# Three of four output projections as three fp32r products, with the parts of context and weights made on POOL and ACT

**Trace summary.** How to read it: one execution, slowest core, us unless ns; L and a number is a source line. 1 busy time by engine, 2 the same in 40 slices (tenths; PEclk the granted TensorE clock), 3 DMA queues, 4 the chain that set the end, 5 groups by cost and what they waited for, 6 DMA issues and landing times.

```text
span 127.1 us, 2148 instructions
## 1 busy us (share of the span) xinstructions
PE 120.0 (94%) x808; PEld 88.5 (70%) x808; DVE 76.6 (60%) x148; ACT 56.8 (45%) x104; POOL 32.7 (26%) x46
## 2 busy tenths in 40 slices
PE   6979999999989989899999999999999999999990
PEld 6856776667655445585687887877878888878760
DVE  2978995678665333749983955575455552255342
ACT  4488343855782856996083457710121011101100
POOL 1125541055225190019999700000000000000000
PEclk9999999999999999999999999999999999999999
DMA  2899980000000000000000000000210000000004
GB/s 68 229 313 391 391 313 3 0 5 0 0 5 3 0 0 5 0 0 0 0 0 5 0 0 0 0 0 0 110 55 5 0 0 0 0 0 0 3 0 165
DMA packets 5209, 6.57 MB, mean 52 GB/s; under 512 B 720, under 2 KB 3152, under 8 KB 5200
## 3 DMA queue, kind: packets, MB, share of 16 engines
q1 hardware_dynamic: 5056, 6.44, 14.7%
q10 hardware_dynamic: 144, 0.00, 0.1%
HBM read 5.40 MB, written 1.05 MB: 51 GB/s over the span
## 4 chain that ended last, share of the span: by engine, by line
PE 80%; DVE 5%; DMA 4%; ACT 4%; SPq 2%; issue 1%; POOL 1%; DVEq 0%; ACTq 0%; POOLq 0%
PE r_banks L216 12%; PE r_banks L218 12%; PE r_banks L217 12%; PE x_bank L216 6%; PE x_bank L218 6%; PE x_bank L217 6%; PE x_bank L253 4%; PE r_banks L297 4%; DMA x<-in_x_t 4%; PE r_banks L281 3%; PE v_bank L320 3%; DVE top L672 3%; PE x_bank L326 3%; ACT prob L490 2%; PE y_bank L264 2%; PE x_bank L334 2%
## 5 line engine op out<-in xcount | busy, mean ns | idle before, releaser
L216 PE MATMUL r_banks<-h_h,w_h 128*128 128x512 f32 x64 | 25.9, 405 | 0.3 <-DVE h_l L699 0.3
L531 ACT ACTIVATE gate<-r_banks 128x512 f32<-128x512 f32 x16 | 9.4, 597 | 37.1 <-PE r_banks L218 37.1
L218 PE MATMUL r_banks<-h_h,w_l 128*128 128x512 f32 x64 | 25.3, 395 | 0.0
L217 PE MATMUL r_banks<-h_l,w_h 128*128 128x512 f32 x64 | 25.2, 393 | 0.0
L708 DVE TENSOR_TENSOR act<-r_banks,gate 128x512 f32<-128x512 f32 x16 | 11.0, 690 | 21.9 <-PE r_banks L218 16.7
L810 POOL TENSOR_TENSOR w_l<-w_s,w_h 128x512 fp32r<-128x512 f32 x12 | 16.6, 1399 | 24.2 <-ACT w_h L459 24.2
L216 PEld LDWEIGHTS r_banks<-h_h,w_h 128*128 128x128 f32 x64 | 12.0, 188 | 3.7 <-issue 1.0
L712 DVE TENSOR_TENSOR act_l<-act,act_h 128x512 fp32r<-128x512 f32 x16 | 14.0, 873 | 0.5
L218 PEld LDWEIGHTS r_banks<-h_h,w_l 128*128 128x128 f32 x64 | 12.0, 188 | 3.1
L217 PEld LDWEIGHTS r_banks<-h_l,w_h 128*128 128x128 f32 x64 | 12.0, 188 | 3.0 <-issue 0.2
L672 DVE TENSOR_REDUCE top<-r_banks 128x8 f32<-128x1024 f32 x8 | 9.8, 1222 | 5.2 <-PE r_banks L281 4.9
(11 more groups left out here) (108 smaller groups left out, 169.5 us busy)
## 6 DMA issues: line engine op xcount, KB each, us to landing
w_s<-in_weights SPq DMA_DIRECT2D x13, 256.0 KB, 6.4
x<-in_x_t SPq DMA_DIRECT2D x3, 256.0 KB, 5.5
out_t<-x SPq DMA_DIRECT2D x3, 256.0 KB, 2.1
tw_s<-in_tw SPq DMA_DIRECT2D x2, 256.0 KB, 4.1
wqkv_s<-in_wqkv SPq DMA_DIRECT2D x1, 320.0 KB, 5.0
x<-in_x_t SPq DMA_DIRECT2D x2, 128.0 KB, 2.8
out_t<-x SPq DMA_DIRECT2D x2, 128.0 KB, 1.9
ident<-in_consts SPq DMA_DIRECT2D x1, 64.0 KB, 5.0
```

Of the source, the lines that this page charges most:

```text
L216: pe.matmul(dst, wh, xh, start=first, stop=False)
L217: pe.matmul(dst, wh, xl, start=False, stop=False)
L218: return pe.matmul(dst, wl, xh, start=False, stop=last)
L531: nc.scalar.activation(gate[:, n % 2, :], r_banks[:, n % 2, :], ACT.Silu).then_inc(g_free, 1)
```

**Timings so far.**

- time, median of 3 (lowest to highest): 129.1 us (129.02 to 129.12)
- the profiled execution's own time: 129.14 us
- its span on the core: 127.1 us
- PE busy: 120.0 us, 94% of the span
- DVE busy: 76.6 us, 60%
- ACT busy: 56.8 us, 45%
- POOL busy: 32.7 us, 26%
- PE's share of the chain that ended last: 80%
- TensorE clock granted: 9 tenths or more in all 40 slices

**Reference program.**

```python
attn = jax.nn.softmax(scores, axis=-1)
ctx = jnp.einsum('bkgst,bktd->bkgsd', attn, v)
ctx = ctx.reshape(b, NQ, s, HD).transpose(0, 2, 1, 3).reshape(b, s, NQ * HD)
x = res + ctx @ Wo.T
res = x
h = ada_rms(x, time_emb, ln2_w, ln2_tw)
mlp = jax.nn.silu(h @ Wg.T) * (h @ Wu.T) @ Wd.T
return res + mlp
```

**Patch.** Three of the four projections, all but the first (`h` = 0, `m` = 0), go through `out_project_cut`: six fp32r matmuls instead of two in fp32. ACT cuts chunk 0 of the weights in step 0 and POOL makes its rest. POOL also cuts the context of each sequence with two operations of 128x256, a copy and a subtraction, into `h2_h` and `h2_l`, which the MLP's input takes later: sequence 0 in step 3, 1 in step 4, 2 and 3 in step 5, 4 to 7 behind the steps. PE waits for all four cuts of a half before its projection.

```diff
+            def out_project_cut(dst, h, m, done):
+                for k in range(KT):
+                    r = slice(k * D + m * P, k * D + (m + 1) * P)
+                    mm = three_pass(dst[:, :], w_h[:, 0, r], w_l[:, 0, r], h2_h[:, k, half(h)], h2_l[:, k, half(h)],
+                                    first=k == 0, last=k == KT - 1)
                 mm.then_inc(done, 1)
...
                 if s == B - 3:
-                    out_project(x_bank[1], 0, 1, wo_done)
+                    pe.wait_ge(wol_ready, 1)
+                    pe.wait_ge(ctxl_ready, HB)
+                    out_project_cut(x_bank[1], 0, 1, wo_done)
...
             pe.wait_ge(ctx_ready, B)
-            out_project(y_bank, 1, 0, wo_late_done)
-            out_project(v_bank, 1, 1, wo_late_done)
+            pe.wait_ge(ctxl_ready, B)
+            out_project_cut(y_bank, 1, 0, wo_late_done)
+            out_project_cut(v_bank, 1, 1, wo_late_done)
...
+            def cut_wo():
+                act_e.wait_ge(ld_w[0], 16)
+                copy(w_h[:, 0, :], w_s[:, 0, :]).then_inc(woh_ready, 1)
...
+                if s == 0:
+                    cut_wo()
                 cut_weights(CUTS_BY_STEP[s])
...
+            def rest_wo():
+                pool.wait_ge(woh_ready, 1)
+                gp.tensor_tensor(w_l[:, 0, :], w_s[:, 0, :], w_h[:, 0, :].bitcast(F32), ALU.subtract).then_inc(wol_ready, 1)
+
+            def cut_ctx(b):
+                pool.wait_ge(ctx_ready, b + 1)
+                gp.tensor_copy(h2_h[:, :, toks(b)], ctx_n[:, :, toks(b)]).then_inc(ctxh_ready, 1)
+                pool.wait_ge(ctxh_ready, b + 1)
+                gp.tensor_tensor(h2_l[:, :, toks(b)], ctx_n[:, :, toks(b)], h2_h[:, :, toks(b)].bitcast(F32),
+                                 ALU.subtract).then_inc(ctxl_ready, 1)
...
                 cut_top(s + 1)
                 if s == 0:
                     scale_x(3)
+                    rest_wo()
+                if 3 <= s < B - 2:
+                    cut_ctx(s - 3)
+                if s == B - 3:
+                    cut_ctx(HB - 1)
                 for _ in range(CUTS_BY_STEP[s]):
                     rest_weight(chunk)
                     chunk += 1
+            for b in range(HB, B):
+                cut_ctx(b)
             for n in range(chunk, CHUNKS):
                 rest_weight(n)
```

More of the change, by code:

```diff
@@ L157, in block_program @@
         wo_late_done = sem("wo_late_done")
+        woh_ready, wol_ready, ctxh_ready, ctxl_ready = sem("woh_ready"), sem("wol_ready"), sem("ctxh_ready"), sem("ctxl_ready")
         sq2_ready, sq2sum_ready, sq2h_ready, sq2l_ready = sem("sq2_ready"), sem("sq2sum_ready"), sem("sq2h_ready"), sem("sq2l_ready")
@@ L328, in out_project @@
                 mm.then_inc(done, 1)
+            def out_project_cut(dst, h, m, done):
[3 more added lines that the diff above has]
+                                    first=k == 0, last=k == KT - 1)
+                mm.then_inc(done, 1)
             def sum_squares():
```

**Effect.** About level: a run takes 0.26% more time than it did.

| | before | after |
|---|---|---|
| time, median of 17 runs each (lowest to highest) | 129.00 us (128.84 to 129.41) | 129.34 us (128.99 to 129.90) |
| ratio of the times, 95% interval | 1 | 1.0026 (1.0015 to 1.0036): 0.34 us slower (0.19 to 0.46) |
| span of the profiled execution | 127.1 us | 127.5 us |
| PE busy | 120.0 us | 119.3 us |
| POOL busy | 32.7 us | 42.7 us |

First POOL's timeline in step 5, which answers to the earlier trace rows; columns as there.

A forecast was written before the change was run, and what follows sets the result against it. The prediction took PE to bound the kernel at both places. Plus 1.3 us in step 5 and minus 0.64 us at the late projections made about 0.65 us slower: 129.75 us, range 129.2 to 130.4.

The forecast's parts named there:

- its sum: Whole kernel: plus 1.3 us in step 5, minus 0.64 us at the late projections, so about 0.65 us slower.
- the late gain: Two late projections: six fp32r passes take 1.40 us against 1.72 us in fp32, saving 0.64 us together, without a wait.
- the step-5 loss: Projection in step 5: PE waits for POOL's cuts of sequences 2 and 3 and ends 1.0 to 1.6 us later.
- ACT's and POOL's added work itself costs nothing: Step 0: ACT's cut of the weights and POOL's rest of them fall into idle time and cost nothing.

**Why the direction was right and the size wrong.**

The change made the kernel slower, by 0.34 us (0.19 to 0.46) where 0.65 us was forecast. The main cause is PE's idle time in step 5: the projection there needs the cut context of four sequences, POOL can start on the last two only behind a weight chunk's rest and a small cut, and PE stands idle for 1.53 us until POOL is done. With the same cuts put ahead of the weight's rest that wait is gone, and the kernel takes 128.06 us, 1.19 us less than the kernel before (0.93 to 1.46).

The step of the prediction that failed is its sum: the two changes of the chain, +1.3 and -0.64 us, were taken as the change of the whole time, and all the rest was put at nothing. The time outside the recorded span shrank by 0.22 us, and step 5 was reached 0.07 us sooner.

| term | forecast, us | trace or runs, us |
|---|---|---|
| step 5: PE waits for POOL's cuts | +1.3 | +1.26 (4.65 to 5.91 from start to start) |
| two late projections, six passes for two fp32 matmuls | -0.64 | -0.64 (3.44 to 2.80) |
| time outside the recorded span | not named | -0.22 (2.02 to 1.80) |
| first score maxima to step 5 | not named | -0.07 (24.90 to 24.83) |
| sum | +0.65 | +0.33; measured +0.34 (0.19 to 0.46) |

- Right: the late gain. One fp32r pass follows the one before by 0.23 us, six take 1.40 us, and an fp32 projection holds PE for 1.72 us. POOL has cut sequences 5 to 7 by 58.01 us, and PE comes at 59.40 us. With the late projections alone changed the kernel took 128.22 us, 0.92 us less than before (0.68 to 1.16). The Trainium skill, "FP8 and Floating Point Precision", TensorE Precision Notes, counts four passes through the array for fp32. Four against three would, as an estimate from that page, make the ratio of the two projections 1.33. The trace gives 1.72 / 1.40 = 1.23: a pass in fp32r takes 0.233 us, and a quarter of an fp32 matmul is 1.72 / 8 = 0.215 us.
- Right: the step-5 loss, by its parts too. A copy of 128x256 took POOL 0.40 us (0.35 to 0.65 was the estimate), a subtraction 0.73 us, two sequences 2.35 us (2.2 to 2.8). PE started at 42.48 us, at the early edge of the forecast 42.5 to 43.1 us, in a trace whose step 5 starts 0.24 us sooner. With the projection in step 5 alone changed the kernel took 130.02 us, 0.79 us more than before (0.53 to 1.03).
- Right: that ACT's and POOL's added work itself costs nothing. With all cuts made and none used, the median span was 127.1 us, as before, and the time 128.89 us, 0.25 us less than before (0.08 to 0.43).
- Wrong: the sum, because it ended with the chain. It was set against the whole time of an execution, which holds about 2 us that stand outside the first and last recorded instruction, and these were taken as fixed. They shrank by 0.22 us. Seventeen tiny memsets at the end of POOL's program, in an otherwise unchanged kernel, bring them from 2.03 to 1.82 us; four unused semaphores leave them at 2.04 us. So a longer program on POOL is enough to shorten this part, whatever the added instructions compute. The whole time of the kernel with the memsets, 129.00 us, can't be told from that of the kernel before (ratio 0.9979 to 1.0016).
- Why a longer program ends cheaper is shown in part. Of the eight kernels run here, six (the changed one, its four variants and the one with the memsets) hold 1.8 us outside the span, two (the kernel before and the one with unused semaphores) 2.0 us. In the six an instruction queue moves four packets of 8 KB within the span, in the two three. In the traces of the two a fourth lies 1.6 us behind the last instruction (at 128.7 us in the kernel before); in the six others there is none, and each has one between 45 and 68 us instead. It fits a fetch that otherwise falls behind the end and now falls within the span. That this fetch takes the 0.2 us is inferred from the eight kernels; no run moved it without lengthening POOL's program. The Trainium skill, "Runtime: NRT & Kernel Launch", Instruction fetch mechanics, has each engine's instructions refilled in blocks of 16 KiB at a cost that is mostly hidden. The traces have such packets (six, 0.10 MB, on another queue) beside those of 8 KB, and 0.2 us that goes with one of the latter.
- Step 5 is reached sooner: the PE operation ahead of its first projection starts 24.82 to 24.83 us behind the first score maxima in the five kernels in which ACT also cuts the projection's weights, and 24.89 to 24.91 us in the three without that cut. Why is open.
- The maxima themselves start at 13.23 us in the trace before and 13.07 us after, since a load of x landed 0.16 us sooner. In the other traces they start between 12.85 and 13.44 us without an order by kernel, so this is taken as scatter of single executions, and differences of whole times are read from the medians and ratios of many runs.
- A small part of the distance to the forecast time is its base: 129.75 us was counted from 129.1 us, and the kernel before took 129.00 us beside the changed one.

**What to carry to other kernels.**

Cheaper passes on a busy engine can need operands that another engine makes, and here that engine's program is in order: find the time at which the last cut can start, which is the end of what stands ahead of it in the queue, and move the cut ahead of work that nobody waits for yet. POOL even sat idle for 1.51 us ahead of the weight's rest while one of the two contexts lay ready. Here the order of a few lines was worth about 1.5 us (0.34 us slower against 1.19 us faster than the kernel before), several times what the change itself moved. When a change is small, add up the time outside the span as well: compare time less span over many runs before a difference of a few tenths is put down to the chain.

**What was not expected of the hardware.**

The time outside the recorded span is the same from run to run within some 0.06 us of its median for one program, and takes one of two values here: 2.02 to 2.04 us (before, and with four more semaphores) or 1.80 to 1.83 us (all six kernels with a longer program on POOL). The granted clock stayed at full speed through PE's idle 1.53 us: from 40.90 to 42.50 us of the trace after, where PE was busy for 0.07 us, it is 1.00.
